# Attention result by tokens, gate folded into its weights, new stage orders

### What is the reference?

```python
def attn(x, conv_w, conv_b, Wp, bp, Ws, bs, A_log, dt_log, Wo, bo):     # x: 32 x 256 x 128
    conv = conv_b + sum(x_pad[:, k:k + L, :] * conv_w[k, 0] for k in range(4))
    proj = conv @ Wp + bp
    B_t, C_t = softplus(proj[..., :64]), tanh(proj[..., 64:])
    u = x @ Ws + bs
    A, dt = -softplus(A_log), softplus(dt_log)
    # per token: state = (1 + dt * A) * state + dt * b_t * u_t; y_t = c_t * state
    return y @ Wo + bo

def ffn(xt, Wr, br, Wup, bup, Wgate, bgate, Wdown, bdown):               # xt: 8192 x 128
    scores = softmax(xt @ Wr + br)                                       # 64 experts
    # sort each expert's scores over the tokens, sum by groups of 64,
    # keep the best 2048 groups, zero all other scores
    fs = where(mask, scores, 0); fs = fs / (fs.sum(-1) + 1e-6)
    h = silu(xt @ Wup + bup) * (xt @ Wgate + bgate) * fs[:, :, None]     # 32 wide per expert
    return einsum(h, Wdown) + fs @ bdown

sa, ca, ga, sb, cb, gb = split(silu(c) @ wmod)    # per sample; |ga|, |gb| at least 0.25
x = x + ga * attn(layernorm(x) * (1 + ca) + sa)
x = x + gb * ffn(layernorm(x) * (1 + cb) + sb)
```

### Which lines change?

The attention gate goes into the output weights, one copy per sample, made at the start through a small trip to DRAM; the attention product then puts tokens on partitions and needs neither the gating on ScalarE nor the transposes back. Biases of that product and of the router become one-row matmuls. The input of the scan comes in one product on 128 partitions, and one logarithm covers both halves. The first guess of the root is a power on GpSimd instead of a logarithm and an exponential on ScalarE. The softmax reads the logits from PSUM, with the maximum as the bias of the exponential and its sum as a by-product. The stage lists have new orders and lags (the deepest is 6 instead of 7). In the last stage the scores of the first two pairs are chosen one pair at a time and stacked by the engines instead of a transfer, the turned result goes to other banks, and it is finished by halves.

```diff
+            sp_eng.wait_ge(x_in, 32)
+            load_pair(1)
+            sp_eng.wait_ge(rows_ready, 2)
+            sp_eng.dma_start(gains_dram, gains_row).then_inc(rows_out, 16)
+            sp_eng.dma_start(bias_dram, bias_row).then_inc(rows_out, 16)
+            sp_eng.wait_ge(x_in, 64)
+            load_pair(2)
+            sp_eng.wait_ge(rows_out, 32)
+            for h in range(2):
+                rows = slice(h * PAIRS, (h + 1) * PAIRS)
+                sp_eng.dma_start(gated_wo[h * N:(h + 1) * N, :, h, :], gains_dram[rows, :].partition_broadcast(N)
+                                 ).then_inc(gains_in, 16)
+                sp_eng.dma_start(gated_bo.rearrange("p (i h d) -> p i h d", h=2, d=D)[:, :, h, :],
+                                 bias_dram[rows, :].partition_broadcast(1)).then_inc(gains_in, 16)
+            with sp_eng.Fori(3, PAIRS) as i:
...
-            stack_fs(0)
...
-                pool.wait_ge(rs_ready[which], i + 1)
-
-                steps = Chain(pool, norm_step[which], i * 5)
+                pool.wait_ge(mv_ready[which], i + 1)
+
+                steps = Chain(pool, norm_step[which], i * 6)
                 guess, square, v, half, out_r = (r[:, k, :] for k in range(1, 6))
+                steps.then_wait(nc.gpsimd.tensor_tensor(v, mv[:, which, :, 1], eps_c.to_broadcast([P, TILES]), ALU.add))
+                steps.then_wait(nc.gpsimd.tensor_tensor(guess, v, half_c.to_broadcast([P, TILES]), ALU.pow))
...
-                nc.gpsimd.tensor_tensor(spo[:], sp[:], pair_cols(over, i % 2, L), ALU.add).then_inc(spo_step, 1)
-                pool.wait_ge(spo_step, i + 1)
+
+                pool.wait_ge(rstd_ready[0], min(i + 3, PAIRS) if isinstance(i, int) else i + 3)
+                wait_pairs(pool, split_done, i - 2)
+                for h in range(2):
+                    cut, rows = slice(h * L, (h + 1) * L), slice(h * N, (h + 1) * N)
+                    nc.gpsimd.tensor_tensor(spo[rows, :], ln_all[0:N, cut], pair_cols(over, i % 2)[:, cut],
+                                            ALU.add).then_inc(spo_step, 1)
+                pool.wait_ge(spo_step, 2 * i + 2)
...
-            run_pairs(pool, ((lambda i: newton(i, 0), 1), (scan_input, 3), (lambda i: newton(i, 1), 5), (split, 6)))
+            run_pairs(pool, ((scan_input, 3), (lambda i: newton(i, 1), 4), (split, 5), (lambda i: newton(i, 0), 0)))
...
+            def gate_wo(i):
+                if not isinstance(i, int) or i > 3:
+                    return
+                if i == 0:
+                    dve.wait_ge(gains_in, 64)
+                for h in range(2):
+                    some = gated_wo[h * N:(h + 1) * N, 4 * i:4 * (i + 1), h, :]
+                    V.tensor_tensor(some, some, wo2[h * N:(h + 1) * N, :].unsqueeze(1).to_broadcast([N, 4, D]),
+                                    ALU.mult).then_inc(gated, 1)
...
-                dve.wait_ge(gates_ready, i + 1)
-                V.tensor_scalar(cd[:], qd[:], -2.0, 1.0, ALU.mult, ALU.add).then_inc(scan_step, 1)
                 dve.wait_ge(bu_ready, i + 1)
                 V.tensor_tensor_scan(state[:], decay_row[:], bu[:], 0.0, ALU.mult, ALU.add).then_inc(scan_step, 1)
 
             def scan_output(i):
-                dve.wait_ge(scan_step, 2 * i + 2)
+                dve.wait_ge(scan_step, i + 1)
                 wait_pairs(dve, wo_done, i)
-                V.tensor_tensor(y[:], cd[:], state[:], ALU.mult).then_inc(y_ready, 1)
+                V.scalar_tensor_tensor(y[:], qd[:], -0.5, state[:], ALU.add, ALU.mult).then_inc(y_ready, 1)
 
             def residual(i):
 
-                dve.wait_ge(tr2_done, i + 1)
-                V.tensor_tensor(pair_cols(xres, i), t2_ps[:], pair_cols(xres, i), ALU.add).then_inc(resid_done, 1)
-
-            def logits(i):
+                dve.wait_ge(wo_done, i + 1)
+                v = pair_cols(xres, i).rearrange("p (h s d) -> p h s d", h=2, d=D)
+                V.tensor_tensor(v, o_ps.rearrange("p (s h d) -> p h s d", h=2, d=D), v, ALU.add).then_inc(resid_done, 1)
+
+            def logits_max(i):
+
                 dve.wait_ge(router_done, i + 1)
-                V.tensor_tensor(lg[:], lg_ps[:, 0:TILES * E].rearrange("p (t e) -> p t e", e=E),
-                                br_row[:].unsqueeze(1).to_broadcast([P, TILES, E]), ALU.add).then_inc(lg_step, 1)
-
-            def logits_max(i):
-                dve.wait_ge(lg_step, 2 * i + 1)
-                V.tensor_reduce(smx[:, 0, :], lg[:], AX.X, ALU.max).then_inc(lg_step, 1)
-
-            def logits_less_max(i):
-                dve.wait_ge(lg_step, 2 * i + 2)
-                V.tensor_tensor(lgm[:], lg[:], smx[:, 0, :].unsqueeze(2).to_broadcast([P, TILES, E]),
-                                ALU.subtract).then_inc(shifted, 1)
-
-            def softmax_sum(i):
+                V.tensor_reduce(smx[:, 0, :], lg_ps[:, 0:TILES * E].rearrange("p (t e) -> p t e", e=E), AX.X,
+                                ALU.min).then_inc(max_ready, 1)
+
+            def softmax_scale(i):
                 dve.wait_ge(exp_done, i + 1)
-                V.tensor_reduce(smx[:, 1, :], exl[:], AX.X, ALU.add).then_inc(sm_step, 1)
-
-            def softmax_scale(i):
-                dve.wait_ge(sm_step, 2 * i + 1)
                 V.reciprocal(smx[:, 2, :], smx[:, 1, :]).then_inc(sm_step, 1)
 
             def softmax(i):
-                dve.wait_ge(sm_step, 2 * i + 2)
+                dve.wait_ge(sm_step, i + 1)
                 wait_pairs(dve, tr4_done, i)
                 V.tensor_tensor(sc[:], exl[:], smx[:, 2, :].unsqueeze(2).to_broadcast([P, TILES, E]),
                                 ALU.mult).then_inc(sc_ready, 1)
 
             run_pairs(dve, (
-                (lambda i: norm(i, 0, xn1, tr1_done), 1), (clamp, 2), (scan, 3), (lambda i: token_sums(i, 0), 0),
-                (scan_output, 3), (lambda i: token_stats(i, 0), 0), (low_weights, 2),
-                (lambda i: norm(i, 1, xn2, tr3_done), 5), (residual, 4), (softmax_sum, 7),
-                (lambda i: token_sums(i, 1), 4), (softmax_scale, 7), (logits, 6), (lambda i: token_stats(i, 1), 4),
-                (logits_max, 6), (softmax, 7), (logits_less_max, 6)))
+                (residual, 4), (logits_max, 5), (lambda i: token_sums(i, 1), 4), (lambda i: norm(i, 0, xn1, tr1_done), 1),
+                (lambda i: token_stats(i, 1), 4), (clamp, 2), (scan, 3), (lambda i: token_sums(i, 0), 0), (scan_output, 3),
+                (lambda i: token_stats(i, 0), 0), (gain_rows, 0), (softmax_scale, 5), (gate_wo, 1), (low_weights, 2),
+                (lambda i: norm(i, 1, xn2, tr3_done), 4), (softmax, 5)))
...
+            def choose_pair(i, part):
+
+                choose(i, part, i * L, L, fsn[:, i * L:(i + 1) * L])
+
+            def choose_two(b, part):
+
+                choose(b + 1, part, b * 2 * L, 2 * L, fsn[:, bass.ds(b % 2 * PT, PT)])
+
+            def fs_low_pair(i):
+                dve.wait_ge(fs_hi_ready, i + 1)
+                dst, f = fs2[:, i * PT:(i + 1) * PT], fsn[:, i * L:(i + 1) * L]
+                V.scalar_tensor_tensor(dst[E:P, 0:L], f[0:E, :], FS_SCALE, dst[0:E, 0:L], ALU.mult,
+                                       ALU.subtract).then_inc(fs2_in, 16)
+                V.scalar_tensor_tensor(dst[E:P, L:PT], f[E:P, :], FS_SCALE, fs_hi[E:P, i * L:(i + 1) * L], ALU.mult,
...
+                    if first:
+                        if d == 1:
+                            choose_pair(1, 0)
+                            choose_pair(1, 1)
+                        if d == 2:
+                            choose_pair(1, 2)
+                            choose_pair(1, 3)
+                        if d == 3:
+                            choose_pair(1, 4)
+                        if d == 4:
+                            fs_low_pair(1)
+                            choose_two(1, 0)
+                        if d >= 5:
+                            choose_two(1, d - 4)
...
-            def rstd_guess(i, which):
-
-                s.wait_ge(mv_ready[which], i + 1)
-                A(rstd[:, which, 0, :], mv[:, which, :, 1], ACT.Ln, bias=eps_c).then_inc(rs_step[which], 1)
-                s.wait_ge(rs_step[which], i + 1)
-                A(rstd[:, which, 1, :], rstd[:, which, 0, :], ACT.Exp, scale=-0.5).then_inc(rs_ready[which], 1)
...
-                wait_pairs(s, y_ready, i - 1)
-                for h in range(2):
-                    cut, rows = slice(h * L, (h + 1) * L), slice(h * N, (h + 1) * N)
-                    A(pair_cols(ub, i % 2, L)[rows, :], u_ps[0:N, cut], ACT.Identity, bias=ssm[0:N, 16:17],
-                      scale=ssm[0:N, 13:14])
+                wait_pairs(s, bu_ready, i - 1)
+                A(pair_cols(ub, i % 2, L), u_ps[:, 0:L], ACT.Identity, bias=ssm[:, 16:17], scale=ssm[:, 13:14])
                 s.wait_ge(clamped, i + 1)
-                for h in range(2):
-                    cut, rows = slice(h * L, (h + 1) * L), slice(h * N, (h + 1) * N)
```

(162 more changed lines are left out.)

109 lines of the change are left out of this document (54 added, 55 removed).

### What did one profiled run look like?

How to read it: one execution, slowest core, us unless ns; L and a number is a source line. 1 busy time by engine, 2 the same in 40 slices (tenths; PEclk the granted TensorE clock), 3 DMA queues, 4 the chain that set the end, 5 groups by cost and what they waited for, 6 DMA issues and landing times.

```text
span 987.6 us, 15135 instructions
## 1 busy us (share of the span) xinstructions
PE 777.6 (79%) x3308; PEld 374.8 (38%) x3308; DVE 831.3 (84%) x1348; ACT 625.6 (63%) x1109; POOL 649.7 (66%) x714
## 2 busy tenths in 40 slices
PE   4677888857999999999999910002599999999997
PEld 2334444443444444444444400001244444444443
DVE  3479888777999999999999997997578787878864
ACT  2688889845999999999999910000244444444543
POOL 1234545534999999999999910000379788878976
PEclk9879979876999999999999965555599999999999
DMA  7210000000545454545444415700387788888840
GB/s 242 85 43 0 1 0 0 0 0 22 211 194 212 193 211 195 208 198 205 201 203 204 200 64 129 296 0 0 112 261 253 252 277 260 269 261 264 269 139 21
DMA packets 62186, 152.03 MB, mean 154 GB/s; under 512 B 6576, under 2 KB 28496, under 8 KB 61648
## 3 DMA queue, kind: packets, MB, share of 16 engines
q1 hardware_dynamic: 50976, 143.59, 40.7%
q10 hardware_dynamic: 11184, 8.16, 2.6%
HBM read 76.23 MB, written 71.30 MB: 149 GB/s over the span
## 4 chain that ended last, share of the span: by engine, by line
DVE 52%; PE 23%; issue 8%; ACT 5%; POOL 4%; DMA 3%; SPq 2%; ACTq 1%; DVEq 1%; POOLq 0%
DVE sort_a L593 8%; DVE high_banks L598 8%; DVE high_banks L596 8%; DVE sort_a L594 8%; PE low_banks L1139 4%; PE high_banks L1112 3%; PE high_banks L1117 3%; PE high_banks L1119 3%; PE high_banks L1118 3%; PE low_banks L998 3%; DMA sort_c<-sort_c 2%; SPq L346 2%; DVE sort_c L493 2%; DVE sort_a L771 2%; DVE high_banks L606 1%
## 5 line engine op out<-in xcount | busy, mean ns | idle before, releaser
L278 POOL TENSOR_TENSOR sort_b<-sort_a,sort_b 128x512 f16<-128x512 f32 x192 | 229.6, 1223 | 178.2 <-ACT sort_b L935 176.8
L411 POOL TENSOR_TENSOR h_ring<-h_ring,s_scan 128x512 f32<-128x512 f32 x256 | 324.9, 1278 | 15.0 <-ACT h_ring L915 8.9
L935 ACT ACTIVATE sort_b<-sort_a 128x512 f16<-128x512 f32 x192 | 113.7, 624 | 154.2 <-DVE sort_a L771 151.7
L909 ACT ACTIVATE s_scan<-low_banks,par 128x512 f32<-128x512 f32 x256 | 175.9, 687 | 1.0
L915 ACT ACTIVATE h_ring<-low_banks,par 128x512 f32<-128x512 f32 x256 | 175.9, 687 | 0.6
L1139 PE MATMUL low_banks<-sort_c,sel 128*128 (+1 forms) x256 | 98.2, 387 | 1.3 <-DVE sort_a L771 1.3
L1046 PE MATMUL low_banks<-h_hi,up_hi 128*128 (+1 forms) x256 | 97.4, 380 | 0.7 <-ACT scores L897 0.7
L1047 PE MATMUL low_banks<-h_lo,up_hi 128*128 (+1 forms) x256 | 97.3, 380 | 0.0
L1048 PE MATMUL low_banks<-h_hi,up_lo 128*128 (+1 forms) x256 | 97.3, 380 | 0.0
L1046 PE MATMUL low_banks<-h_hi,gate_hi 128*128 (+1 forms) x256 | 97.3, 380 | 0.0
L1047 PE MATMUL low_banks<-h_lo,gate_hi 128*128 (+1 forms) x256 | 97.3, 380 | 0.0
(11 more groups left out here) (214 smaller groups left out, 1534.1 us busy)
## 6 DMA issues: line engine op xcount, KB each, us to landing
gated_up<-h_ring SPq DMA_DIRECT2D x128, 512.0 KB, 2.6
h_ring<-gated_up SPq DMA_DIRECT2D x32, 512.0 KB, 4.3
h_hi<-gated_up SPq DMA_DIRECT2D x32, 512.0 KB, 4.9
h_lo<-gated_up SPq DMA_DIRECT2D x32, 512.0 KB, 4.5
xres<-in_x SPq DMA_DIRECT2D x32, 128.0 KB, 2.2
up_hi<-gated_up SPq DMA_DIRECT2D x8, 512.0 KB, 4.2
up_lo<-gated_up SPq DMA_DIRECT2D x8, 512.0 KB, 5.0
gate_hi<-gated_up SPq DMA_DIRECT2D x8, 512.0 KB, 5.2
```

The lines of the kernel that those rows point to most:

```text
L278: ops.tensor_tensor(act_lo[:, k % RING, :], act[:, k % RING, :], act_hi[:, k % RING, :], ALU.subtract).then_inc(done, 1)
L411: nc.gpsimd.tensor_tensor(h, h, silu_up[:, k % 4, :], ALU.mult).then_inc(gated_up, 1)
L909: A(silu_up[:, k % 4, :], bank[k % 2][:], ACT.Silu, bias=bup_c[:, k:k + 1], scale=1.0 / W_SCALE).then_inc(silu_done, 1)
```

### What were the times without the change?

| what | value |
|---|---|
| median of three runs | 987.13 us |
| profiled execution, its own time | 989.35 us |
| span of the profile | 987.6 us |
| busy PE, DVE, ACT, POOL | 777.6, 831.3, 625.6, 649.7 us |
| same in 120 to 160 us (first stage) | 33.1, 33.6, 34.5, 18.1 of 40 us |
| granted TensorE clock there | 0.87 of full speed |
| same busy times in 800 to 850 us (last stage) | 46.9, 40.2, 23.4, 40.3 of 50 us |
| granted TensorE clock there | 1.00 |

### What was predicted before the run?

The prediction took a longer ring of waits between engines, some 15 us per first-stage step, to bound the change: 987 + 30 (first stage) - 7 (last stage) = 1010 us, range 955 to 1040.

### Faster or slower?

New time over old: 1.0659, so slower.

The kernel after takes 1051.2 us (median of four, 1050.3 to 1052.52) where the kernel before takes 986.65 us: a ratio of 1.0659, interval 1.0636 to 1.0682. It is slower by 64.6 us.

What follows compares the result with a forecast made beforehand.

Steps and rivals of the forecast that it cites:

- the ring: First stage: VectorE waits for this step's router before normalizing the next pair; 15 us a step against 11.5, 42 us more.
- the half microsecond for the clamp: First stage: the step is some 14.5 us, or 15 us if the clamp holds the first affine.
- the projection with its input product: First stage, TensorE: projection with its state input takes about 5 us of each step.
- the attention product: First stage, TensorE: attention product takes 1.7 us of each step.
- the router's bias product: First stage, TensorE: router takes 1.1 us plus a bias product, which got no time of its own.
- the first four transposes: First stage, TensorE: covered by the 1.6 us that the step's sum gives to transposes.
- The ends: Both ends of the first stage: one step fewer and lighter steps return about 12 us.
- The last stage: Last stage: no stacking transfer for first two pairs, half the choosing, smoother handoffs: 7 us less; TensorE nearly full.
- The way to the other side: First stage: ring overlaps more, step follows loads at about 9.7 us, stage ends 27 us sooner, near 953 us; faster 0.29.
- a few tenths: First stage, TensorE: swapping four transposes for two bias products adds a few tenths of a us per pair.

### Why was the prediction right in its cause and wrong in its size?

**The main cause.** The kernel is slower because of the new order of the stages. In the new order VectorE waits for the router's logits before it normalizes the next pair, and TensorE reaches the next router only at the end of projection, attention product and two sets of transposes. That closes a ring of 17.1 us per pair where a step took 11.5 us before; twelve such steps are 12 x 5.5 = 66 of the 81 us that the first stage lost. Moving only the normalization and the clamp ahead of that wait brought the kernel from 1051.2 to 1004.02 us in a single run (step 13.66 us). With all the new operations in the old order, and the residual moved to the front, it took 971.52 us, and its first stage ended at 240.5 us, against 237.1 us before and 318.25 us after. The residual has to move because in the new work it reads the attention product straight from PSUM and holds its only buffer: left at its old place it cost 35.7 us (1007.19 us). The old operations in the new order took 1165.51 us in a single run, with a step of 23.9 us. So in these orders the new operations shortened the ring.

**The ring was named rightly, its length was not.** The prediction summed the ring to 15 us and the trace shows 17.1 us (the step from 150.88 to 167.98 us). (Its terms add up to 14.8 us, not to the 14.5 it wrote, before the half microsecond for the clamp.) What it took too low were pieces on TensorE:
- the projection with its input product, taken as 5 us, runs from 158.74 to 165.03 us, 6.3 us;
- the attention product, taken as 1.7 us, takes 2.2 us, of which the first 1.05 us is its one-row bias product;
- the router's bias product, named but given no time, takes 0.6 us (152.03 to 152.65 us);
- the first four transposes take 1.11 us, where the second four take 0.60 us.

The half microsecond for the clamp was about right: the first affine starts 0.4 us after the transposes end (157.27 to 157.69 us), while ScalarE takes the clamped projection.

The first and the last of these pieces ran in part at the lower of TensorE's two clock levels, 1.2 GHz instead of 2.4 GHz. In this step the granted clock was 1.00 of full speed through the 1.33 us gap ahead of the router and through the router; it fell to 0.50 inside the 2.40 us gap in which TensorE waits for the normalization, at about 155.4 us, and was 0.50 until about 162.2 us: through the first transposes, the 1.47 us gap, the input product and the first part of the projection. After that it was 1.00 again, the attention product included. Over 120 to 160 us the mean was 0.77, against 0.87 before. The two halves of the input product took 1.22 and 1.06 us here, and 0.60 and 0.59 us at a granted clock of 1.00 in the kernel with the old order and the residual in front. So the longest gap of the ring was followed by longer busy parts as well. (The Trainium skill, "TensorE: Matmul & The Clock Gate", Part 1, says that the array's clock is halved when it has been little busy; the fall to 0.50 in the longest gap here agrees.)

**The ends cost instead of giving back.** The prediction returned 12 us for one step fewer and lighter steps at both ends. From the start of the last projection to the sort it took 42.7 us before and takes 55.2 us after, 12.5 us more. The last steps are a second ring: logit maximum, statistics, root on GpSimd, second normalization, transposes, affine, router. They take 13 us each against 8 us before. Two routers in a row after, two second normalizations in a row before, and two routers' bias products in a row with the new operations in the old order and the residual in front:

```profile
299.88 1.91 PE high_banks L1099 x8
...
312.70 1.91 PE high_banks L1099 x8
```

```profile
217.05 2.34 DVE sort_c L493 x4
225.07 2.34 DVE sort_c L493 x4
```

```profile
227.06 1.21 PE high_banks L1094 x2
...
233.31 1.22 PE high_banks L1094 x2
```

In this last kernel a late step takes 6.3 us and the whole stretch 41.5 us (198.94 to 240.47 us), though its root has the same power of 1.0 us on GpSimd and TensorE's granted clock is 0.50 there too (221 to 240 us; in the kernel after 280 to 300 us). So here as well it is the order, with its lags, that costs, and not the new operations: in the new one the logit maximum stands ahead of the statistics, and the softmax of the same step ahead of the transposes. Which of the two entries costs more was not tried. Half the error of the first stage is here.

**The last stage was worth three times as much.** The prediction gave it 7 us, with the argument that TensorE was nearly full there. It was at 94 to 97%, idle 11.8 of the 245 us from 705 to 950 us, most of it behind the transfers that stack the scores of the later pairs. In the kernel after TensorE has no such wait. From the first weighted product to the end it takes 269.6 us where it took 284.9 us, and the first weighted product comes 5 us sooner. Put into the kernel before by itself, the new last stage brought 20.6 us (966.59 us). So the first stage was missed by 51 us and the last by 13 us the other way.

**The way to the other side was not reached.** The prediction's rival had the step fall to the loads, 9.7 us, for 953 us in all. In the best order tried, the old one with the residual in front, ScalarE's busy time per step fell from 9.9 to 6.7 us and VectorE's from 9.7 to 8.9 us, but the mean step was 11.9 us, with TensorE busy 37 of 40 us at a granted clock of 0.83. Two of its steps (105.80 to 125.44 us) came down to 9.8 and 9.9 us: there the granted clock was 1.00, and TensorE alone was busy 9.2 and 9.3 us. Steps of 12.3 to 14.3 us had a clock of 0.74 to 0.78. Before, TensorE was busy 8.4 to 8.5 us in the steps at 0.98 to 1.00; so the new operations add some 0.8 us on it, where the prediction said a few tenths. In that order the new operations of the first stage brought nothing: 971.52 us with them, 966.59 us with the new last stage alone.

**What stays open.** The remaining 13.66 us per step, with the normalization moved ahead, were read from that kernel's trace (TensorE's own order, with a wait for each affine), and no run took these waits away. Nor was it tried what keeps TensorE's clock down in some steps of the best order and not in others.

### What carries over to other kernels?

When engines take their work in fixed orders, busy times say little: write down, for the steady step, which entry waits for which other entry of the same step, follow the waits around until they close, and sum the ring. An entry that waits for a late result belongs behind those that others wait for; a result that is now read straight from its buffer moves the release of that buffer, so its reader has to move forward as well. And where a ring leaves TensorE a long gap, look in rows which clock level the pieces behind it ran at: here 6.8 us of each 17.1 us step ran at 0.50, and the sum had been made with shorter times.

### What did the runs show of the hardware that was not expected?

On GpSimd a power of 128 x 4 elements took 1.01 us (the median; 1.46 us at most), where a multiply or add of the same tile took 0.20 us: the root with its power took 2.6 us there, against 1.3 us for the six operations before. On ScalarE an exponential with a sum showed as two instructions, 0.31 and 0.20 us for 128 x 64 elements, so four of them took 1.3 us where one exponential over all 128 x 256 took 0.41 us. An addition on GpSimd took the same time on 64 partitions as on 128 (0.72 and 0.73 us for 256 columns), so the scan input, now in two halves, took 1.6 us where one addition took 0.73 us before.
